# Value blocks of the hyperbolic attention: written across the partition halves by ScalarE and VectorE in place of products with a selection matrix

### What does this kernel compute?

```python
def plin(x, w, b):
    return expmap0(logmap0(x) @ w + b)
...
xn = layer_norm(logmap0(x))
xm = expmap0(xn * (1 + sc_msa) + sh_msa)
q = _to_heads(plin(xm, w_q, b_q))
k = _to_heads(plin(xm, w_k, b_k))
v = _to_heads(plin(xm, w_v, b_v))
qt, kt, vt = (logmap0(q), logmap0(k), logmap0(v))
scores = jnp.einsum('bhqd,bhkd->bhqk', qt, kt) / math.sqrt(HD)
attn = jax.nn.softmax(scores, axis=-1)
out_h = expmap0(jnp.einsum('bhqk,bhkd->bhqd', attn, vt))
attn_out = plin(_from_heads(out_h), w_o, b_o)
```

### What was edited?

The value blocks are cleared once by a GpSimd memset at the start of the stage. Where a sequence's rows already lie in the partition half that a head's block wants, ScalarE copies them from the scaled rows (vsame, two copies a tile). Where they lie in the other half, VectorE reads the unscaled rows in one half, multiplies by the head factor and writes the other half (vother, two products a tile, a tile earlier in the pipeline). The two products with the selection matrix and the two masking products go. The steps that waited for them wait for the new ones.

```diff
--- before.py
+++ after.py
@@ -191,12 +191,18 @@
         several = lambda name, n: [ctx.enter_context(nc.semaphore(f"{name}{i}")) for i in range(n)]
         self.out_stored = several("out_stored", 4)
         self.cleared = ctx.enter_context(nc.semaphore("cleared"))
+        self.blanked = ctx.enter_context(nc.semaphore("blanked"))
         self.gates = nc.dram_tensor("gates", (NB, 2 * D), F32, kind="Internal").ap()
         self.gated_out, self.gate_in = ctx.enter_context(nc.semaphore("gated_out")), several("gate_in", 2)
         self.moe = [Routed(several, n) for n in range(2)]
 
         self.first, self.opened, self.pending = True, {}, None
         self.open(NAMES[0])
+
+    def blank(self, eng, ins):
+
+        ins.then_inc(self.blanked, 1)
+        eng.wait_ge(self.blanked, 1)
 
     def open(self, name):
         held = ExitStack()
@@ -1515,7 +1521,7 @@
 
 
 
-SIGNALS["tiles"] = dict(picked=1, xn=1, xT=1, um=1, us=1, usq=1, unp=1, qkvp=1, smax=1, sln=2, sfac=1, rawd=2, rsq=1, hred=2, hsum=1, hln=2, hfac=2, scd=1, tq=1, qkT=1, kblock=1, vdup=1, values=1, scores=2, mx=2, shifted=2, probs=2, turned=2, probs_t=2, heads=1, rsum=1, headed=1, osq=1, ored=1, osum=1, oln=2, ofac=1, tdone=1, tsq=1, tkept=1, back=1, back_t=1, zp=1, zc=1)
+SIGNALS["tiles"] = dict(picked=1, xn=1, xT=1, um=1, us=1, usq=1, unp=1, qkvp=1, smax=1, sln=2, sfac=1, rawd=2, rsq=1, hred=2, hsum=1, hln=2, hfac=2, scd=1, tq=1, qkT=1, kblock=1, vsame=1, vother=1, scores=2, mx=2, shifted=2, probs=2, turned=2, probs_t=2, heads=1, rsum=1, headed=1, osq=1, ored=1, osum=1, oln=2, ofac=1, tdone=1, tsq=1, tkept=1, back=1, back_t=1, zp=1, zc=1)
 
 
 def stage_tiles(core):
@@ -1539,6 +1545,7 @@
         kb = [core.at(w, KD, BT, HH, NS), core.at(WA + 3 * K1, KD, BT, HH, NS)]
         p = two(w + 2 * K1, KD, HH * NS)
         pt = core.at(w + 4 * K1, KD, 4 * P)
+        w_v2 = w + 5 * K1
         v2 = [[core.at(w + 5 * K1 + 544 * i + 272 * b, HEADS // 2, 2, HD + 1) for b in range(BT)] for i in range(4)]
         small = w + 5 * K1 + 4 * 544
         mr, t2 = two(small, 2), two(small + 4, 1)
@@ -1558,7 +1565,17 @@
         on, tb = two(w + 3328, D), two(w + 3840, D)
         sq4 = core.at(w + 4352, D)
         heads = lambda a: a.rearrange("p (h d) -> p h d", d=HD)
-        half = bc(bc(const(core, "half"), 1, HEADS // 2), 3, HD)
+        blank = core.at(w_v2, 4 * 544)
+
+        def quarter(values, rows, b, a):
+
+            half, src = slice(NS * a, NS * a + NS), slice(NS * b, NS * b + NS)
+            v = rows[src, 2 * D:3 * D].rearrange("p (h a d) -> p h a d", h=HEADS // 2, a=2)[:, :, a, :]
+            return values[b][half, :, a, 0:HD], v
+
+        def factor(b, a):
+
+            return bc(hsc[NS * b:NS * b + NS, 2 * HEADS:3 * HEADS].rearrange("p (h a) -> p h a", a=2)[:, :, a], 2, HD)
 
         def iterate(eng, body):
 
@@ -1587,6 +1604,7 @@
 
             @block.gpsimd
             def _(pool):
+                core.blank(pool, pool.memset(blank, 0.0))
                 for i in range(4):
                     for b in range(BT):
                         pool.tensor_copy(v2[i][b][:, :, :, HD], bc(const(core, "half"), 1, HEADS // 2))
@@ -1613,7 +1631,8 @@
                     n = N[2]
                     if n is not None:
                         pool.wait_ge(*g["hfac"].done(n, 2))
-                        before(pool, "vdup", n, 1)
+                        before(pool, "tq", n, 1)
+                        before(pool, "vsame", n, 1)
                         g["scd"].mark(pool.tensor_tensor(heads(sc[(i - 2) % 2]), heads(raw[(i - 2) % 2]), bc(hsc, 2, HD), ALU.mult), n)
                     n = N[7]
                     if n is not None:
@@ -1630,7 +1649,7 @@
                     n = N[3]
                     if n is not None:
                         pe.wait_ge(*g["scd"].done(n, 1))
-                        before(pe, "values", n)
+                        before(pe, "qkT", n)
                         for q in range(4):
                             ins = pe.transpose(core.bank(5)[:, q * P:(q + 1) * P], sc[(i - 3) % 2][:, q * P:(q + 1) * P], eye)
                         ins.then_inc(g["tq"].sem, 1)
@@ -1664,13 +1683,6 @@
                             ins = pe.transpose(core.bank(2)[:, q * P:(q + 1) * P], p[(i - 5) % 2][:, m, q * P:(q + 1) * P], eye)
                         ins.then_inc(g["turned"].sem, 1)
 
-                    n = N[3]
-                    if n is not None:
-                        pe.wait_ge(*g["qkT"].done(n, 1))
-                        for b in range(BT):
-                            ins = pe.matmul(core.bank(5)[:, b * D:(b + 1) * D], const(core, "dup")[:, b * P:(b + 1) * P], sc[(i - 3) % 2][:, 2 * D:3 * D],
-                                            start=True, stop=True)
-                        ins.then_inc(g["vdup"].sem, 1)
                     n = N[1]
                     if n is not None:
                         pe.wait_ge(*g["usq"].done(n, 1))
@@ -1699,7 +1711,8 @@
                     n = N[5]
                     if n is not None:
                         pe.wait_ge(*g["probs_t"].done(n, 2))
-                        pe.wait_ge(*g["values"].done(n, 1))
+                        pe.wait_ge(*g["vsame"].done(n, 1))
+                        pe.wait_ge(*g["vother"].done(n, 1))
                         if N[1] is not None:
                             pe.wait_ge(*g["smax"].done(N[1], 1))
                         else:
@@ -1731,6 +1744,10 @@
                         act.wait_ge(*g["tq"].done(n, 1))
                         before(act, "scores", n, 1)
                         g["qkT"].mark(act.activation(qkT[(i - 3) % 2], core.bank(5, 4, P), ACT.Copy), n)
+                        before(act, "heads", n, 3)
+                        for b in range(BT):
+                            ins = act.activation(*quarter(v2[(i - 3) % 4], sc[(i - 3) % 2], b, b), ACT.Copy)
+                        g["vsame"].mark(ins, n)
                     n = N[2]
                     if n is not None:
                         act.wait_ge(*g["rawd"].done(n, 2))
@@ -1844,14 +1861,13 @@
                         r = raw[(i - 1) % 2]
                         g["rawd"].mark(dve.scalar_tensor_tensor(r[:, 0:2 * D], core.bank(3), su, b_qkv[:, 0:2 * D], ALU.mult, ALU.add), n)
                         g["rawd"].mark(dve.scalar_tensor_tensor(r[:, 2 * D:3 * D], core.bank(4)[:, 0:D], su, b_qkv[:, 2 * D:3 * D], ALU.mult, ALU.add), n)
-                    n = N[3]
-                    if n is not None:
-                        dve.wait_ge(*g["vdup"].done(n, 1))
+                    n = N[2]
+                    if n is not None:
+                        dve.wait_ge(*g["hfac"].done(n, 2))
                         before(dve, "heads", n, 3)
                         for b in range(BT):
-                            src = core.bank(5)[:, b * D:(b + 1) * D].rearrange("p (a b c) -> p a b c", a=HEADS // 2, b=2)
-                            ins = dve.tensor_tensor(v2[(i - 3) % 4][b][:, :, :, 0:HD], src, half, ALU.mult)
-                        g["values"].mark(ins, n)
+                            ins = dve.tensor_tensor(*quarter(v2[(i - 2) % 4], raw[(i - 2) % 2], b, 1 - b), factor(b, 1 - b), ALU.mult)
+                        g["vother"].mark(ins, n)
                     n = N[0]
                     if n is not None:
                         dve.wait_ge(*g["picked"].done(n, 1))
```

### What did one profiled run look like?

The page is one execution under the profiler, slowest core; times in us unless marked ns, Lnnn a source line. Parts: engine busy times, 40 slices in busy tenths (PEclk is TensorE's granted clock), DMA queues, the critical chain, the costliest instruction groups (busy, mean ns, idle before and its releaser), DMA issues. The chain is left out here.

```text
span 3054.9 us, 39728 instructions
## 1 busy us (share of the span) xinstructions
PE 2444.7 (80%) x12454; PEld 1665.1 (55%) x12454; DVE 1544.2 (51%) x3507; ACT 1111.1 (36%) x2881; POOL 970.3 (32%) x962
## 2 busy tenths in 40 slices
PE   5888878778799299996588953878887999997997
PEld 3454544444568156664355642444544677785876
DVE  3454546665533678886677637453344122223325
ACT  2222225655512155664344434223232233332331
POOL 2333323222075555553255532010001000006344
PEclk9999998788899599998789975989998999997999
DMA  6100000000149200000000000000000100002554
GB/s 235 46 0 0 0 1 1 1 0 0 76 161 293 68 1 0 0 0 14 8 14 8 1 38 26 1 0 0 0 0 1 63 0 0 0 0 78 161 166 149
DMA packets 72393, 122.89 MB, mean 40 GB/s; under 512 B 8289, under 2 KB 57826, under 8 KB 71138
## 3 DMA queue, kind: packets, MB, share of 16 engines
q1 hardware_dynamic: 60002, 88.05, 8.5%
q0 software_dynamic: 12288, 33.57, 3.5%
HBM read 69.03 MB, written 52.56 MB: 40 GB/s over the span
## 5 line engine op out<-in xcount | busy, mean ns | idle before, releaser
L2718 PEld LDWEIGHTS ps<-sb 128*128 128x128 f32 x1536 | 186.4, 191 | 54.6 <-DVE sb L2776 43.4
L2718 PE MATMUL ps<-sb 128*128 128x64 f32 x1536 | 191.8, 275 | 26.0 <-DVE sb L2776 24.1
L346 POOL TENSOR_TENSOR sb<-sb 128x512 f32<-128x512 f32 x128 | 129.5, 1044 | 257.0 <-ACT sb L600 188.0
L2437 POOL TENSOR_TENSOR sb<-sb 128x1024 f32<-128x1024 f32 x8 | 18.8, 2345 | 463.0 <-DVE sb L2588 463.0
L2506 PE MATMUL ps<-sb 128*128 128x512 f32 x256 | 133.5, 682 | 7.4 <-ACT sb L2536 7.4
L1610 POOL TENSOR_TENSOR sb<-sb 128x512 f32<-128x512 f32 x128 | 129.5, 1044 | 6.8 <-ACT sb L1733 6.8
L767 PE MATMUL ps<-sb 128*128 (+1 forms) x192 | 101.7, 694 | 36.6 <-DVE sb L909 24.3
L2167 PE MATMUL ps<-sb 128*128 128x512 f32 x256 | 123.1, 638 | 3.5 <-DVE sb L2334 3.5
L795 PE MATMUL ps<-sb 64*128 64x256 f32 x512 | 111.2, 489 | 18.2 <-DVE sb L909 18.0
L909 DVE TENSOR_TENSOR sb<-ps,sb 128x512 f32<-128x512 f32 x128 | 85.3, 687 | 76.6 <-PE ps L795 52.3
L2702 PE MATMUL ps<-sb 128*128 (+1 forms) x408 | 121.5, 404 | 2.4 <-PEq L2673 2.4
(11 more groups left out here) (472 smaller groups left out, 5970.2 us busy)
## 6 DMA issues: line engine op xcount, KB each, us to landing
sb<-xs SPq DMA_DIRECT2D x80, 256.0 KB, 3.7
ys<-sb SPq DMA_DIRECT2D x80, 256.0 KB, 2.8
xs<-sb SPq DMA_DIRECT2D x20, 512.0 KB, 15.5
sb<-w_exp SPq DMA_DIRECT2D x1, 4616.0 KB, 15.4
sb<-x SPq DMA_DIRECT2D x8, 512.0 KB, 3.8
sb<-gates SPq DMA_DIRECT2D x16, 256.0 KB, 4.3
out<-sb SPq DMA_DIRECT2D x32, 128.0 KB, 2.7
sb<-w_hyper SPq DMA_DIRECT2D x1, 3076.0 KB, 12.0
```

Of the source, the lines that this page charges most:

```text
L346: ins = pool.tensor_tensor(self.kb[:, m, b, :, :], bc(keys(m, b), 1, HH), bc(const(self.core, "head"), 2, NS), ALU.mult)
L2718: ins = pe.matmul(gate(i, n)[:, m, :], W[n][:, KD + k, m * P:(m + 1) * P], x[:, k, :], start=False, stop=(k == KD - 1), skip_group_check=True)
```

### What were the times without the change?

| what | value |
|---|---|
| median of 3 runs | 3062.11 us (3060.09 to 3064.8) |
| profiled execution, its own time | 3056.74 us |
| span of its profile | 3054.9 us |
| TensorE busy, whole span | 2444.7 us (80%) |
| TensorE busy, 1110 to 1160 us | 47.47 of 50 us, granted clock 1.00 |
| VectorE, ScalarE, GpSimd busy, same stretch | 40.76, 29.77, 27.17 us |
| the removed products' records (L1671) | first start 1062.2 us, last 1407.2 us |

### What happened to the run time?

The edit hardly moved the run time (+0.4%).

| | before | after |
|---|---|---|
| median, 12 runs each | 3054.78 us (3049.7 to 3064.8) | 3067.82 us (3066.42 to 3072.26) |
| ratio, 95% interval | | 1.004 [1.003, 1.0049] |
| span of the profile | 3054.9 us | 3064.9 us |
| this stage, first GpSimd instruction to the first VectorE instruction of the next stage | 395.30 us | 405.51 us |
| mean time of a tile, over whole turns of the loop of four | 11.105 us | 11.435 us |

The kernel became 0.4% slower, about 13 us by the medians and 10 us by the profiles; all of the 10 us lie in this stage. The three runs shown with the kernel before lay high within its spread: its median over twelve is 7 us lower.

The account below looks back on a forecast made before the run. The prediction took TensorE to look full (busy 47.5 of 50 us) in this stage. Late maxima +4 us and the memset 2.0 us sum to +6, minus perhaps 1 for VectorE's shorter writes: 3067 us, between 3048 and 3078.

Parts of the forecast that it names:

- TensorE gets a wait of nearly the length of the removed products in their place: Next tile's norm product on TensorE: ScalarE's square ends 0.4 to 0.6 us later, so only 0.1 to 0.3 us is gained.
- the delayed maximum falls into the long case in nearly every tile: VectorE's small head-sum maximum, delayed 0.4 us, takes 1.04 us beside GpSimd's products instead of 0.19, in nearly every tile.
- the size of that loss: Tiles of this stage: the gain is given back and about 0.2 us more, in some 24 tiles, +4 us.
- the term for VectorE: VectorE's value writes become smaller, which matters little: minus perhaps 1 us.
- The memset: Clearing 2,176 columns ahead of the stage's first GpSimd step, hidden by nothing: 2.0 us.
- The faster rival: Small maximum does not slip and each tile keeps 0.5 of the 0.75 us: about 3048 us; chance of faster 0.24.

### Why was the prediction right about the way it went and short by half in size?

The main cause of the measured loss (0.4%, about 13 us by the medians) is a wait of VectorE for GpSimd. A small maximum over the head sums stands on the way to TensorE's second turn, in which the second half of the softmax weights is turned: ScalarE works on this maximum before it copies out the first half. Before, the maximum took 0.19 us in three tiles of four, since it began in the last 0.1 us of one of GpSimd's 1.0 us products; in the fourth it met the next product and took 1.04 us. After the change it takes 0.69 us in the middle case: in the loop it now begins 0.1 to 0.45 us into the second product, and ends with it. With the maximum and its twin for the output sums replaced by instructions with the same work that don't wait for GpSimd (0.21 and 0.17 us all through the loop; the tiny constant added as a bias by ScalarE), and everything else as changed, a tile took 10.945 us instead of 11.435, and the kernel 3055.11 us, a ratio to the kernel before of 1.0007 [0.9997, 1.0017]: the loss is gone. The twin's wait went with it, but that wait was there before the change as well (0.59 us in the middle case, 0.63 after). How much of the 0.49 us a tile belongs to each of the two was not run.

The Trainium skill (SBUF — State Buffer, "Who interferes with whom") says that a VectorE instruction with two SBUF inputs contends with a GpSimd instruction that reads SBUF, that one in a 2-port mode, which a tensor_scalar can enter, contends with GpSimd, that the one that issues second blocks until the first is through, and that on this chip a tensor_reduce never contends. By that rule the maximum waits as tensor_tensor, and as tensor_scalar if it runs in a 2-port mode, which no row tells, and not as tensor_reduce; the traces agree: 0.21 to 1.00 us as tensor_tensor, 0.19 to 0.97 us as tensor_scalar and 0.205 to 0.207 us as tensor_reduce.

Point by point:

- The step that TensorE gets a wait of nearly the length of the removed products in their place was right. Removing them saves 0.75 us a tile, but two ScalarE copies of 0.31 us each now stand ahead of the squares, and the next tile's norm product needs the last square. It started 3.58 us after TensorE began the tile (its turn of q and k) before, and 3.50 after in three tiles of four, 3.78 in the fourth. The forecast gain of 0.1 to 0.3 us was 0.08 at best.
- The step that the delayed maximum falls into the long case in nearly every tile was right. The kernel before with two idle copies put in the same place shows it alone: 0.5 to 0.6 us for each maximum in the loop, 11.20 us a tile instead of 11.105.
- The step that failed is the size of that loss, with the term for VectorE. The prediction took a tile to lose 0.2 us, in 24 tiles, put at +4 us (the product is 4.8), and took VectorE's smaller writes for a saving of 1 us. A tile lost 0.33 us, which makes 7.9 us in the 24 tiles of the loop. VectorE's part grew instead: the stretch that holds its two new products took 1.29 us instead of 1.05. The first of them waits 0.16 us for another GpSimd instruction, and the pair does not overlap its neighbours as the masking products did. Moved to where GpSimd is idle, they took 0.59 instead of 0.75 us and a tile 0.13 us less (11.305 us), and the kernel 3061.67 us.
- What the prediction did not see is the loop that this closes. Late maxima and longer writes make VectorE late for the next tile's first step, the scaling of the turned rows: 1.35 to 1.71 us after TensorE began the tile instead of about 1.20. Before, VectorE waited for TensorE there (12.3 us in a stretch of 200); after, it never did. From this step GpSimd's products and the squares follow, so one tile's loss is handed to the next. With the maxima's waits taken away and the longer writes kept, the step came at 1.19 to 1.28 us again, so the writes alone do not make it late. How much of the 0.33 us this part makes was not run by itself.
- The memset was right: 1.91 us against 2.0, and the stage's first VectorE step came 2.03 us later.
- The time forecast (3067 us) came out closer than the reasoning was, and that is luck: it started from a median of three runs, 3062.11 us, that twelve runs put at 3054.78. The change that it forecast was +5 us, and the measured one about +13; a change within 0.2% was held slightly likelier (0.39) than a loss (0.37), and it was a loss.
- The faster rival (the maximum does not slip, each tile keeps 0.5 us, 3048 us) names the right condition, but not what it is worth: without the maxima's wait a tile of the changed kernel took 0.16 us less than before, and the kernel was level with it, 3055.11 us with the two instructions kept and 3050.57 us, a ratio of 0.9993 [0.9983, 1.0004], with them left out. The late square still holds the norm product back: it started 3.50 us after TensorE began the tile, and 2.98 with the copies moved out of the square's way.

The removed products were worth something all the same. With the two maxima left out of both, and the copies moved to where ScalarE waits for TensorE anyway, a tile took 10.43 us instead of 11.07 and the kernel 3040.7 us instead of 3052.22; to the kernel before that is 0.9953 [0.9937, 0.9969]. Moving the copies alone gave 3059.6 us, a ratio of 1.0007 [0.9993, 1.0021], since the maximum was still caught; leaving the maxima out of the kernel before gave 0.9994 [0.9983, 1.0004], no change that can be told. The whole saving needs both.

### What carries over to other kernels?

Work taken off the busiest engine is worth what the next wait leaves of it: before counting it, look when the next instruction's input is ready, and whether the work that replaces the old stands ahead of that input on its engine. A short VectorE instruction that costs nothing extra at one moment can cost a whole GpSimd instruction 0.15 us later (0.19 us when it began 0.1 us before the end of a GpSimd product, 1.04 us when it began 0.05 us into the next), so ask of each delay what it runs into, not only how long it is. Where a short step on the critical chain runs beside long GpSimd instructions, a form that did not wait here (a tensor_reduce, or the constant added as a ScalarE bias) takes it out of their way.

### What did the runs show of the hardware?

- A VectorE instruction that waits for GpSimd shows no idle time before it: its record starts right behind the instruction ahead of it and ends under 0.1 us after GpSimd's does (maximum 1163.70 to 1164.52, GpSimd's second product to 1164.47). It is found by the spread of one line's durations (189 to 974 ns for the same 51 columns), not in the list of waits.
- A tensor_tensor against a constant column spread over 51 elements waited like the tensor_scalar: 0.67 us beside a running GpSimd product. A tensor_tensor with one of its two inputs in PSUM, the subtraction behind the scores, did not wait: all 64 took 0.69 us, half of the loop's beginning 0.16 to 0.28 us before the end of a GpSimd product and half away from them.
- A ScalarE copy of 64x128 took 0.31 us, against 0.40 us for a square of 128x256: half the partitions and half the columns saved a quarter of the time.
